# A new instruction order for a retention, attention and expert-routing kernel

**Profile.** How to read it: one execution, slowest core, us unless ns; L and a number is a source line. 1 busy time by engine, 2 the same in 40 slices (tenths; PEclk the granted TensorE clock), 3 DMA queues, 4 the chain that set the end, 5 groups by cost and what they waited for, 6 DMA issues and landing times.

```text
span 226.0 us, 5056 instructions
## 1 busy us (share of the span) xinstructions
PE 215.6 (95%) x1794; PEld 186.3 (82%) x1794; DVE 178.6 (79%) x548; ACT 154.2 (68%) x278; POOL 87.5 (39%) x108
## 2 busy tenths in 40 slices
...
## 3 DMA queue, kind: packets, MB, share of 16 engines
...
## 4 chain that ended last, share of the span: by engine, by line
PE 74%; DVE 10%; ACT 5%; issue 5%; POOL 4%; DMA 1%; DVEq 0%; POOLq 0%; ACTq 0%
PE bankm L878 20%; PE bankm L867 20%; PE bank L758 4%; PE bankf L750 4%; POOL prodv L340 4%; PE bankf L691 3%; PE bankf L699 3%; PE bank L789 2%; ACT L499 2%; PE bank L805 2%; PE bank L780 2%; PE bank L767 2%; PE bankf L730 2%; PE bank L824 2%; PE bankf L708 2%
## 5 line engine op out<-in xcount | busy, mean ns | idle before, releaser
L878 PE MATMUL bankm<-w,hT 128*128 128x128 f32 x512 | 66.8, 277 | 0.1
L867 PE MATMUL bankm<-x2T,w 128*128 128x256 f32 x256 | 65.2, 385 | 1.0 <-DVE res L1182 1.0
L878 PEld LDWEIGHTS bankm<-w,hT 128*128 128x128 f32 x512 | 63.5, 192 | 3.2 <-issue 1.1
L647 ACT ACTIVATE hT<-bankm 128x512 f32<-128x512 f32 x64 | 37.3, 596 | 26.3 <-PE bankm L867 25.9
L499 ACT ACT_TABLE_LOAD x42 | 53.9, 1283 | 1.5 <-PEq L1224 0.7
L1182 DVE SCALAR_TENSOR_TENSOR res<-bankm,gate,res 128x128 f32<-128x128 f32 x128 | 38.5, 342 | 19.1 <-PE bankm L878 18.3
L867 PEld LDWEIGHTS bankm<-x2T,w 128*128 128x128 f32 x256 | 45.0, 190 | 7.0 <-DVE res L1182 1.8
L332 POOL TENSOR_TENSOR prod<-qkv 128x384 f32<-128x384 f32 (+5 forms) x12 | 20.3, 1712 | 10.1 <-ACT qkv L509 10.1
L340 POOL TENSOR_TENSOR prodv<-attn_exp,qkv 128x384 f32<-128x384 f32 (+5 forms) x12 | 18.1, 1535 | 8.4 <-ACT attn_exp L615 8.4
L1076 DVE TENSOR_REDUCE ao<-prodv 128x128 f32<-128x256 f32 (+6 forms) x14 | 16.7, 1216 | 0.7 <-POOL prodv L340 0.4
L484 POOL TENSOR_TENSOR cum<-cum,sel 128x8 bf16<-128x8 bf16 x16 | 3.3, 204 | 27.0 <-DVE sel L1150 26.4
...
## 6 DMA issues: line engine op xcount, KB each, us to landing
...
```

Source lines behind the costliest of these rows:

```text
L647: eng.activation(hT[:, n % NM], m_banks[n % NM][:].rearrange("p (t n) -> p t n", t=NF), ACT.Gelu_apprx_tanh).then_inc(sem("gelu"), 1)
L867: last = mm(m_banks[n % NM][:, t * SLEN:(t + 1) * SLEN], w1[:, e, t * P:(t + 1) * P], x2T[:, i], start=True, stop=True)
L878: last = mm(m_banks[n % NM][:, c * D:(c + 1) * D], hT[:, n % NM, t, c * P:(c + 1) * P], w2[:, e, t], start=(t == 0), stop=(t == NF - 1))
```

**Timings so far.**

| what | value |
|---|---|
| median of 3 runs | 228.65 us (227.85 to 228.66) |
| profiled execution | span 226.0 us (its own time is not among the three listed) |
| granted TensorE clock | 9 in tenths (90% or more) in all 40 slices |
| VectorE busy | 79% of the span, 548 instructions |
| ScalarE busy | 68%, 278 instructions |
| GpSimd busy | 39%, 108 instructions |
| chain that ended last | TensorE 74%, VectorE 10%, ScalarE 5%, GpSimd 4% |

**Task.**

```python
x = x + attn(layernorm(x))         # retention: 8 heads, rotated q and k, decay mask,
                                   # rms-normed heads, silu gate, output product wo
h  = layernorm(x)
ln1 = layernorm(h) * ln1_w + ln1_b
q, k, v = split(ln1 @ qkv_w.T)     # 16 heads of 8, 4 key/value groups
ao  = softmax(mask(q @ k.T / sqrt(8))) @ v      # over the 8 sequences
h1  = h + ao @ proj_w.T
x2  = layernorm(h1) * ln2_w + ln2_b
probs = softmax(x2 @ router_w); top 2 of 8 experts, weights renormalised,
capacity 640 tokens per expert
h1 + sum over chosen e of p_e * (gelu(x2 @ w1[e]) @ w2[e])
return x + that
```

**Patch.** The list ORDER is replaced. The set of stages, the code of each stage, the buffers and the semaphores stay. 24 p_warm stages are in both lists. The diff is long; these are its beginning, the part around attention of sequence 4, and its end.

```diff
 ORDER = """
-p_warm:0 p_warm:1 p_warm:2 p_warm:3 p_warm:4 a_stats:0 p_warm:5 p_warm:6 a_aggr:0 a_rstd:0 p_warm:7 p_warm:8
-a_xh:0 a_T:0 p_warm:9 p_warm:10 a_xT:0 a_qk:0 a_vmm:0 a_rotate:0 p_warm:11 p_warm:12 a_v:0 p_warm:13 p_warm:14
-a_g:0 a_rotated:0 a_stats:1 a_tanh:0 a_kT:0 p_warm:15 a_aggr:1 a_knat:0 a_silu:0 a_qo:0 a_state_mm:0 a_state:0
...
-c_ahead:3 b_exp:4 c_where:3 a_mask:6 b_prodv:4 m_fc1_5:2 c_half:3 m_gelu_4:2 a_out:6 a_out_rest:6 c_base:3
-c_onehot:3 b_sum:4 b_rstd:5 a_T:7 b_sub:5 m_fc2_4:2 a_xT:7 c_select:3 c_cum:3 c_gsel:3 c_rank:3 m_acc_3:2
-b_core:5 a_qk:7 c_gate:3 b_hid:5 m_acc_4:2 m_gelu_5:2 m_fc1_6:2 a_rotate:7 a_osq:6 b_T:5 m_fc1_7:2 m_gelu_6:2
-b_l1T:5 a_ms:6 b_ao:4 a_rotated:7 b_qkv:5 a_vmm:7 a_qo:7 m_gelu_7:2 m_fc2_5:2 b_kv:5 b_norm:4 a_v:7 a_kcum:7
...
-m_gelu_4:7 m_fc1_5:7 m_acc_3:7 m_fc2_4:7 m_gelu_5:7 m_fc1_6:7 m_acc_4:7 m_fc2_5:7 m_gelu_6:7 m_fc1_7:7 m_acc_5:7
-m_fc2_6:7 m_gelu_7:7 m_fc2_7:7 m_acc_6:7 m_acc_7:7
+p_warm:0 p_warm:1 p_warm:2 p_warm:3 a_stats:0 p_warm:4 a_aggr:0 p_warm:5 a_rstd:0 p_warm:6 a_xh:0 p_warm:7 a_T:0
+p_warm:8 a_xT:0 p_warm:9 a_qk:0 a_vmm:0 a_rotate:0 p_warm:10 a_v:0 a_g:0 a_rotated:0 p_warm:11 a_stats:1 a_kT:0
+a_tanh:0 a_kcum:0 a_knat:0 a_qo:0 a_state_mm:0 a_silu:0 p_before:0 p_warm:12 a_state:0 a_stats:2 a_scores:0 a_aggr:1
...
+m_fc1_5:2 a_mask:6 b_exp:4 m_fc2_3:2 b_rstd:5 b_prodv:4 c_rank:3 a_out:6 m_acc_3:2 a_out_rest:6 b_ao:4 m_gelu_4:2
+m_fc1_6:2 a_osq:6 b_sub:5 m_gelu_5:2 a_T:7 m_fc2_4:2 c_base:3 a_xT:7 m_gelu_6:2 b_core:5 a_qk:7 m_acc_4:2 b_hid:5
+c_gate:3 b_sum:4 a_vmm:7 c_cum:3 a_rotate:7 b_T:5 a_v:7 m_fc1_7:2 b_l1T:5 a_ms:6 a_weight:6 a_rotated:7 b_qkv:5
+m_fc2_5:2 b_kv:5 b_norm:4 m_gelu_7:2 b_prod:5 b_aoT_mm:4 m_acc_5:2 a_g:7 b_aoT:4 a_tt:6 b_proj:4 m_fc2_6:2 b_h1:4
...
+m_fc1_4:7 m_gelu_3:7 m_fc2_2:7 m_gelu_4:7 m_fc2_3:7 m_acc_2:7 m_fc1_5:7 m_acc_3:7 m_fc1_6:7 m_gelu_5:7 m_fc2_4:7
+m_gelu_6:7 m_fc2_5:7 m_acc_4:7 m_fc1_7:7 m_acc_5:7 m_fc2_6:7 m_gelu_7:7 m_fc2_7:7 m_acc_6:7 m_acc_7:7
```

More of the change, by code:

```diff
@@ L51 @@
 ORDER = """
-p_warm:0 p_warm:1 p_warm:2 p_warm:3 p_warm:4 a_stats:0 p_warm:5 p_warm:6 a_aggr:0 a_rstd:0 p_warm:7 p_warm:8
-a_xh:0 a_T:0 p_warm:9 p_warm:10 a_xT:0 a_qk:0 a_vmm:0 a_rotate:0 p_warm:11 p_warm:12 a_v:0 p_warm:13 p_warm:14
-a_g:0 a_rotated:0 a_stats:1 a_tanh:0 a_kT:0 p_warm:15 a_aggr:1 a_knat:0 a_silu:0 a_qo:0 a_state_mm:0 a_state:0
-a_kcum:0 a_scores:0 a_rstd:1 a_qkc:0 a_rowsums:0 a_mask:0 p_warm:16 a_s2:0 a_out:0 a_xh:1 a_out_rest:0 a_stats:2
-a_T:1 a_stats:3 a_osq:0 a_ms:0 a_xT:1 a_weight:0 a_qk:1 a_tt:0 a_ln:0 a_aggr:2 a_vmm:1 a_xh:2 a_rotate:1 a_rs:0
@@ L57 @@
[L57 to L91, removed]
@@ L92 @@
-a_rowsums:6 m_gelu_3:2 m_fc2_2:2 b_stats:5 a_s2:6 b_max:4 a_scores:6 m_acc_2:2 c_best:3 b_aggr:5 m_fc2_3:2
-c_ahead:3 b_exp:4 c_where:3 a_mask:6 b_prodv:4 m_fc1_5:2 c_half:3 m_gelu_4:2 a_out:6 a_out_rest:6 c_base:3
-c_onehot:3 b_sum:4 b_rstd:5 a_T:7 b_sub:5 m_fc2_4:2 a_xT:7 c_select:3 c_cum:3 c_gsel:3 c_rank:3 m_acc_3:2
-b_core:5 a_qk:7 c_gate:3 b_hid:5 m_acc_4:2 m_gelu_5:2 m_fc1_6:2 a_rotate:7 a_osq:6 b_T:5 m_fc1_7:2 m_gelu_6:2
-b_l1T:5 a_ms:6 b_ao:4 a_rotated:7 b_qkv:5 a_vmm:7 a_qo:7 m_gelu_7:2 m_fc2_5:2 b_kv:5 b_norm:4 a_v:7 a_kcum:7
@@ L97 @@
[L97 to L115, removed]
-m_fc1_6:5 m_gelu_5:5 m_fc2_5:5 m_gelu_6:5 m_fc1_7:5 m_acc_5:5 b_scores:7 m_fc1_0:6 m_gelu_7:5 m_fc2_6:5 b_hid:7
@@ L117 @@
-m_gelu_0:6 m_fc2_7:5 b_max:7 m_fc2_0:6 m_acc_6:5 b_exp:7 b_prodv:7 m_fc1_1:6 m_acc_7:5 b_sum:7 m_fc1_2:6
-m_gelu_1:6 m_acc_0:6 m_fc2_1:6 b_ao:7 m_gelu_2:6 m_fc1_3:6 m_fc2_2:6 m_gelu_3:6 m_fc2_3:6 m_acc_1:6 b_norm:7
-m_fc1_4:6 m_acc_2:6 b_aoT_mm:7 m_acc_3:6 m_fc1_5:6 m_gelu_4:6 b_aoT:7 b_proj:7 m_gelu_5:6 m_fc1_6:6 b_h1:7
-c_stats:7 c_base:7 m_fc2_4:6 c_aggr:7 c_rstd:7 m_fc2_5:6 m_acc_4:6 c_core:7 m_fc1_7:6 m_acc_5:6 m_gelu_6:6 c_T:7
-m_gelu_7:6 m_fc2_6:6 c_x2T:7 m_fc2_7:6 m_acc_6:6 c_logits:7 m_acc_7:6 m_fc1_0:7 c_best:7 c_where:7 c_onehot:7
@@ L122 @@
-m_fc1_1:7 c_select:7 m_gelu_0:7 c_ahead:7 c_cum:7 c_rank:7 m_gelu_1:7 m_fc2_0:7 c_half:7 c_gsel:7 m_fc1_2:7
-c_gate:7 m_acc_0:7 m_fc2_1:7 m_gelu_2:7 m_fc1_3:7 m_acc_1:7 m_fc2_2:7 m_gelu_3:7 m_fc1_4:7 m_acc_2:7 m_fc2_3:7
-m_gelu_4:7 m_fc1_5:7 m_acc_3:7 m_fc2_4:7 m_gelu_5:7 m_fc1_6:7 m_acc_4:7 m_fc2_5:7 m_gelu_6:7 m_fc1_7:7 m_acc_5:7
-m_fc2_6:7 m_gelu_7:7 m_fc2_7:7 m_acc_6:7 m_acc_7:7
+p_warm:0 p_warm:1 p_warm:2 p_warm:3 a_stats:0 p_warm:4 a_aggr:0 p_warm:5 a_rstd:0 p_warm:6 a_xh:0 p_warm:7 a_T:0
@@ new lines @@
+p_warm:8 a_xT:0 p_warm:9 a_qk:0 a_vmm:0 a_rotate:0 p_warm:10 a_v:0 a_g:0 a_rotated:0 p_warm:11 a_stats:1 a_kT:0
+a_tanh:0 a_kcum:0 a_knat:0 a_qo:0 a_state_mm:0 a_silu:0 p_before:0 p_warm:12 a_state:0 a_stats:2 a_scores:0 a_aggr:1
+a_qkc:0 a_rstd:1 p_warm:13 a_mask:0 a_rowsums:0 p_warm:14 a_s2:0 p_warm:15 p_warm:16 a_out:0 a_xh:1 a_out_rest:0
+p_warm:17 a_osq:0 p_warm:18 a_T:1 a_ms:0 a_xT:1 a_weight:0 a_tt:0 a_qk:1 a_ln:0 a_aggr:2 a_stats:3 a_vmm:1 a_xh:2
+a_rs:0 a_rotate:1 p_warm:19 a_v:1 a_g:1 a_og:0 a_wo:0 a_rotated:1 a_tanh:1 a_kT:1 a_qo:1 a_silu:1 p_warm:20 a_knat:1
@@ new lines @@
+a_x1:0 a_state_mm:1 b_stats:0 b_aggr:0 a_state:1 b_rstd:0 a_kcum:1 a_scores:1 b_core:0 p_warm:21 a_qkc:1 b_T:0
+a_aggr:3 a_mask:1 a_rowsums:1 b_l1T:0 a_rstd:2 b_qkv:0 a_out:1 b_sub:0 a_xh:3 a_T:2 a_stats:4 a_out_rest:1 a_stats:5
+a_xT:2 b_kv:0 a_stats:6 a_qk:2 b_hid:0 a_osq:1 b_aoT_mm:0 a_s2:1 a_rotate:2 a_ms:1 b_aoT:0 a_vmm:2 b_proj:0 a_tt:1
+a_v:2 a_rotated:2 p_warm:22 b_h1:0 a_ln:1 c_stats:0 c_base:0 a_rs:1 a_kT:2 c_aggr:0 a_weight:1 a_knat:2 c_rstd:0
+a_state_mm:2 a_aggr:4 a_og:1 a_g:2 a_state:2 a_kcum:2 a_wo:1 a_tanh:2 c_core:0 a_qo:2 a_silu:2 a_qkc:2 c_T:0
@@ new lines @@
+p_warm:23 a_x1:1 c_x2T:0 a_xh:4 a_rowsums:2 a_stats:7 b_stats:1 c_logits:0 a_s2:2 a_aggr:5 a_aggr:6 c_best:0
+c_where:0 a_scores:2 c_onehot:0 c_ahead:0 c_select:0 b_aggr:1 a_aggr:7 m_fc1_0:0 a_mask:2 a_rstd:4 b_rstd:1 m_fc1_1:0
+c_cum:0 a_out:2 b_sub:1 a_xh:5 m_gelu_0:0 a_T:3 c_rank:0 a_out_rest:2 a_xT:3 c_half:0 m_gelu_1:0 a_qk:3 c_gsel:0
+a_osq:2 c_gate:0 b_core:1 m_fc2_0:0 a_rotate:3 b_T:1 a_ms:2 b_l1T:1 a_vmm:3 a_tt:2 a_rotated:3 m_fc1_2:0 a_weight:2
+a_ln:2 m_acc_0:0 b_hid:1 a_kT:3 a_qo:3 b_qkv:1 a_v:3 m_fc2_1:0 b_kv:1 a_rs:2 b_prod:1 m_fc1_3:0 a_knat:3 b_scores:1
@@ new lines @@
+a_og:2 a_state_mm:3 m_acc_1:0 a_g:3 a_state:3 m_gelu_2:0 b_max:1 a_wo:2 a_tanh:3 a_kcum:3 a_silu:3 m_fc2_2:0 a_qkc:3
+a_x1:2 a_rowsums:3 m_acc_2:0 b_exp:1 b_prodv:1 m_fc1_4:0 a_s2:3 b_sum:1 a_scores:3 b_ao:1 m_fc1_5:0 b_norm:1
+m_gelu_3:0 a_mask:3 b_aoT_mm:1 m_fc2_3:0 b_aoT:1 m_gelu_4:0 b_proj:1 a_T:4 m_fc2_4:0 b_stats:2 a_xT:4 m_gelu_5:0
+b_h1:1 a_qk:4 c_stats:1 b_aggr:2 c_aggr:1 m_acc_3:0 b_sub:2 a_out:3 a_rotate:4 a_xh:6 b_rstd:2 a_out_rest:3 c_rstd:1
+a_vmm:4 a_osq:3 c_core:1 a_ms:3 a_v:4 a_weight:3 a_rotated:4 m_fc2_5:0 a_tt:3 b_hid:2 m_acc_4:0 m_fc1_6:0 a_ln:3
@@ new lines @@
+a_kcum:4 a_rs:3 c_T:1 a_kT:4 a_g:4 a_knat:4 a_og:3 c_x2T:1 a_state_mm:4 c_logits:1 a_qkc:4 a_state:4 m_fc1_7:0
+c_best:1 m_acc_5:0 c_base:1 a_tanh:4 a_wo:3 b_core:2 a_qo:4 a_silu:4 m_fc1_0:1 c_ahead:1 c_where:1 c_half:1
+m_gelu_6:0 c_onehot:1 c_select:1 a_x1:3 m_gelu_7:0 c_rank:1 a_rowsums:4 b_stats:3 c_gsel:1 m_fc2_6:0 a_s2:4 c_gate:1
+b_T:2 m_acc_6:0 a_scores:4 b_l1T:2 b_aggr:3 m_gelu_0:1 b_sub:3 b_qkv:2 a_mask:4 c_cum:1 m_fc2_7:0 b_kv:2 b_prod:2
+m_fc1_1:1 a_T:5 m_acc_7:0 a_out:4 b_rstd:3 b_scores:2 a_xT:5 b_core:3 a_out_rest:4 b_max:2 a_qk:5 a_osq:4 b_exp:2
@@ new lines @@
+a_ms:4 a_rotate:5 b_prodv:2 b_T:3 a_vmm:5 b_l1T:3 m_fc2_0:1 b_hid:3 b_sum:2 a_rotated:5 b_ao:2 b_qkv:3 m_gelu_1:1
+m_fc1_2:1 b_kv:3 b_norm:2 a_v:5 a_weight:4 b_prod:3 b_aoT_mm:2 a_kT:5 m_fc2_1:1 a_tt:4 b_aoT:2 m_gelu_2:1 m_acc_0:1
+a_knat:5 b_proj:2 a_state_mm:5 b_h1:2 m_fc2_2:1 c_stats:2 c_base:2 a_ln:4 c_aggr:2 a_kcum:5 m_fc1_3:1 a_rs:4
+m_acc_1:1 a_g:5 c_rstd:2 b_scores:3 a_og:4 m_fc1_4:1 m_acc_2:1 a_qkc:5 a_wo:4 m_gelu_3:1 c_core:2 a_tanh:5 m_fc1_5:1
+a_state:5 a_qo:5 a_silu:5 m_gelu_4:1 c_T:2 b_max:3 m_fc2_3:1 c_x2T:2 a_x1:4 m_gelu_5:1 c_logits:2 a_rowsums:5
@@ new lines @@
+c_best:2 c_where:2 c_onehot:2 m_fc2_4:1 m_acc_3:1 a_s2:5 b_stats:4 a_scores:5 c_select:2 c_ahead:2 m_acc_4:1 b_aggr:4
+m_fc1_6:1 a_mask:5 b_sub:4 b_exp:3 b_rstd:4 b_prodv:3 m_fc1_7:1 a_out:5 m_gelu_6:1 b_ao:3 a_out_rest:5 m_gelu_7:1
+a_xh:7 m_fc2_5:1 a_osq:5 c_half:2 c_rank:2 a_T:6 b_core:4 m_acc_5:1 a_ms:5 a_xT:6 b_sum:3 a_qk:6 c_gsel:2 a_tt:5
+a_vmm:6 c_gate:2 a_ln:5 b_norm:3 a_rotate:6 b_T:4 a_v:6 m_fc2_6:1 b_l1T:4 m_fc2_7:1 a_rs:5 a_weight:5 a_rotated:6
+m_fc1_0:2 m_acc_6:1 b_qkv:4 m_acc_7:1 m_gelu_0:2 a_og:5 a_kT:6 m_fc1_1:2 b_kv:4 c_cum:2 b_aoT_mm:3 a_kcum:6 a_g:6
@@ new lines @@
+b_aoT:3 a_knat:6 m_gelu_1:2 b_hid:4 b_proj:3 a_tanh:6 b_prod:4 m_fc2_0:2 b_h1:3 c_stats:3 a_state_mm:6 m_acc_0:2
+m_fc1_2:2 a_silu:6 a_wo:5 c_aggr:3 b_scores:4 c_rstd:3 a_qkc:6 m_fc2_1:2 c_core:3 m_fc1_3:2 m_gelu_2:2 a_x1:5
+a_state:6 a_qo:6 c_T:3 m_acc_1:2 m_fc2_2:2 c_x2T:3 b_max:4 c_logits:3 b_stats:5 a_rowsums:6 c_best:3 b_aggr:5
+m_acc_2:2 m_fc1_4:2 a_s2:6 c_where:3 c_ahead:3 c_onehot:3 c_half:3 c_select:3 m_gelu_3:2 a_scores:6 c_gsel:3
```

(16 more changed lines are left out.)

13 lines of the change are left out of this document (added).

**Estimate beforehand.** The prediction took TensorE's in-order stream, busy 215.59 of 226.00 us, to set the end. From 228.65 us it took 1.5 us, a third to a half of 2.7 to 4 us of VectorE time, giving 227.15 us, range 223.4 to 231.4.

**After the run.** Change in run time: +0.36%.

The new order is not faster. Its median is 229.04 us (228.64 to 229.43, 11 runs) against 228.10 us (227.81 to 228.75, 11 runs) for the kernel before: ratio 1.0036, 95% interval 1.0025 to 1.0048, so 0.94 us between the medians in the wrong direction. The profiled execution's span is 227.3 us.

A forecast was written before the change was run, and what follows sets the result against it.

The forecast's parts named there:

- TensorE's stream sets the end: Whole span: TensorE's in-order stream sets the end, busy 215.59 of 226.00 us and idle for only 10.4 us.
- 2.7 to 4 us of stretched VectorE time could come back: VectorE beside GpSimd: router's core 1.7 us, scan 1.0 us; some 2.7 us, perhaps 4 with small SBUF operations.
- A third to a half of it reaches TensorE, 1.5 us: Where m_acc frees an expert bank or x1 and core2 feed TensorE: part of the VectorE time arrives, 1.5 us.
- The change removes nothing on TensorE: TensorE: no instruction or warm-up product removed; gain from the remaining 4.7 us idle, some of the ends, and hidden stalls.
- The way to the slower side: VectorE waits behind GpSimd's sequence 4 value product, banks free later, idle grows, 231 us; slower by over 0.5%: chance 0.33.

The follow-up runs named there:

- all five kernels with the new tail: The new order and four mixes of old and new order that keep its order after 176 us; ratios to the kernel before 1.0036, 1.0049, 1.0040, 1.0033, 1.0019.
- the pairs alone: Old order up to the router's logits of sequence 7 (208 us), then the new order with paired experts, against the kernel before: 228.40 us, ratio 1.0003.
- the stretch from 176 to 208 us alone: Old order with the new order only from 176 us to the logits of sequence 7, without pairs, against the kernel before: 228.23 us, ratio 0.9996.
- the late variance alone: Old order with b_aggr and b_sub of sequence 7 moved to just before the router core of sequence 6, against the kernel before: 228.25 us, ratio 1.0011.

**Why the prediction was wrong.**

The prediction was that the new order would be 1.5 us faster; the kernel became 0.94 us slower by the medians (ratio 1.0036, interval 1.0025 to 1.0048). The measured time lies inside the stated range of 223.4 to 231.4 us, but that range was wide enough for either direction; a change within 0.5%, as this one is, was given a chance of 0.20.

The main cause that the runs show is the order of the last 50 us. With the old order up to 176 us and the new one behind it the kernel took 228.52 against 228.22 us (ratio 1.0019, 1.0008 to 1.0030); with the new order up to 176 us and the old one behind it, 228.20 us (1.0005, 0.9995 to 1.0015). In the traces of all five kernels with the new tail it costs 0.50 to 0.53 us. Two places add up to it. The experts of the last sequence run in pairs (two first products, then two second products, where the old order took turns), and the second first-product of two of the pairs waits 0.16 us for a bank; the last expert comes 0.28 us later. And VectorE's variance for attention of sequence 7 was put so late that GpSimd's subtraction, which waits for it, runs into the router's core of sequence 6, whose two instructions take 0.90 us in place of 0.60; that leaves 0.22 to 0.27 us at the last sequence's experts. The traces show both steps, each with only one part changed, but the times of those single changes do not resolve effects of 0.1%: the pairs alone gave 1.0003, the stretch from 176 to 208 us alone 0.9996, and the late variance alone 1.0011. That the tail as a whole costs time is shown by the measured times; its split is read from traces.

The rest of the 0.94 us was not placed. The two joins at 176 us give 1.0019 and 1.0005, together 1.0024 against 1.0036, and their intervals are too wide to say whether anything is missing. A cost of the new places of the zero products stays possible: put into the old order, they gave 1.0010 (0.9998 to 1.0021), with four of twelve executions at 228.78 us and eight at or below 228.38. The median of the kernel before itself moved between 228.10 and 228.38 us from one set of runs to another.

- *TensorE's stream sets the end.* Right: of 0.30 us lost in its order at 179 us, 0.27 us arrives at the end, and the 0.28 us lost among the last experts arrives in full.
- *2.7 to 4 us of stretched VectorE time could come back, because the new order avoids work that runs long beside GpSimd.* This step failed first. The 2.7 us were there, but not as a stretch of every instruction: the router's core has a median of 342 ns in both kernels, and the excess sat in four instructions of up to 1758 ns, each of which met a running GpSimd instruction. The new order has six such instructions in the groups looked at, with 3.5 us over the medians. VectorE's busy time fell by 1.2 us in all, but the router's core, put at 1.7 us of the gain, grew from 442 to 472 ns on average. The pair at 178 us is one case seen in full: 0.60 us before, 0.90 us where a GpSimd subtraction ran beside it. What counts is which of the collisions the order moves.
- *A third to a half of it reaches TensorE, 1.5 us.* This failed outright: with the new order up to 176 us and the old one behind it, the kernel is level with the kernel before, 228.20 against 228.22 us.
- *The change removes nothing on TensorE.* True of the count, and the wrong place to stop. TensorE's own order changed, and in the last sequence, where nothing but the experts is left, pairs in place of alternation cost 0.28 us. The end of the list stood in the diff.
- *The way to the slower side*, VectorE standing behind GpSimd's value product for sequence 4 and 231 us, was not what the traces show: the loss of the tail is 0.5 us, and it arises behind 176 us, at sequences 6 and 7.

The new order's trace by itself would have led to a false answer: it is 0.95 us late by 31 us, as much as the whole loss, and putting the old front before the new rest still gave 1.0040 (1.0023 to 1.0058).
